# A Runge-Kutta scan beside a feed-forward net: the remainders of the stages as linear forms with precomputed coefficients

**Profile.** One profiled execution on the slowest core, in us unless ns is written; L12 is line 12 of the kernel. 1 busy time (PEld: TensorE's weight loads), 2 busy tenths in 40 slices (PEclk: granted clock), 3 DMA queues, 4 the chain that ended last, 5 costly groups with the idle time before them and its releaser, 6 DMA issues.

```text
span 364.8 us, 9985 instructions
## 1 busy us (share of the span) xinstructions
PE 297.8 (82%) x2711; PEld 159.9 (44%) x2711; DVE 313.3 (86%) x1330; ACT 181.3 (50%) x696; POOL 223.1 (61%) x650
## 2 busy tenths in 40 slices
PE   3235486787788988998899989998899889999994
PEld 2123332344344544454444545454455444555452
DVE  2888999999999989998999989998999899996560
ACT  4657665765464554545444544545454545453230
POOL 3888877776676766676577656765667557740000
PEclk9999998889989999999999999999999999999999
DMA  6994761402531222422333233322221213327343
GB/s 162 245 256 112 218 229 26 120 2 65 109 60 36 46 54 42 54 54 43 58 58 58 43 58 58 58 43 47 48 52 37 60 29 57 58 55 106 58 69 78
DMA packets 83326, 28.43 MB, mean 78 GB/s; under 512 B 76866, under 2 KB 82788, under 8 KB 83300
## 3 DMA queue, kind: packets, MB, share of 16 engines
q1 hardware_dynamic: 83300, 28.13, 37.2%
HBM read 12.39 MB, written 1.05 MB: 37 GB/s over the span
## 4 chain that ended last, share of the span: by engine, by line
DVE 58%; issue 16%; PE 10%; POOL 6%; ACT 3%; DMA 2%; DVEq 1%; SPq 1%; POOLq 0%; ACTq 0%
DVE hid L755 12%; DVE base L658 8%; DVE hid L765 8%; DVE cubic L634 4%; PE ps_gate L860 3%; DVE slope L626 3%; PE ps_up L860 3%; PE ps_out L897 2%; DVE qdp L652 2%; DVE y L666 2%; DVE pk L642 2%; DVE q_raw L669 2%; DVE dsum L650 2%; DVE q_new L674 2%; DVE wd L695 2%
## 5 line engine op out<-in xcount | busy, mean ns | idle before, releaser
L897 PE MATMUL ps_out<-wd,hidT 128*128 128x512 f16 x224 | 77.7, 381 | 0.7 <-DMA hidT<-hid 0.7
L755 DVE SCALAR_TENSOR_TENSOR hid<-ps_up,comb,silu 128x96 f32<-128x96 f32 (+2 forms) x288 | 68.7, 297 | 6.4 <-issue 3.3
L852 PE MATMUL ps_scan<-th_lo,coup_hi 128*128 128x32 f16 x256 | 43.7, 184 | 35.9 <-POOL th_lo L401 35.2
L502 ACT ACTIVATE th_hi<-y 128x64 f16<-128x64 f32 x96 | 24.4, 254 | 93.3 <-DVE y L666 93.3
L847 PE MATMUL ps_scan<-th_hi,coup_hi 128*128 128x32 f16 x256 | 46.2, 183 | 20.4 <-ACT th_hi L502 15.2
L899 PE MATMUL ps_out<-wd,hidT 128*128 128x256 f16 x224 | 61.2, 273 | 0.0
L765 DVE TENSOR_TENSOR hid<-hid 128x256 f16<-128x256 f32 x112 | 48.6, 466 | 8.1 <-ACT hid L556 8.1
L401 POOL TENSOR_TENSOR th_lo<-th,th_hi 128x64 f16<-128x64 f32 x128 | 47.1, 368 | 9.5 <-ACT th L503 6.3
L847 PEld LDWEIGHTS ps_scan<-th_hi,coup_hi 128*128 128x128 f16 x256 | 25.8, 101 | 53.8 <-ACT th_hi L502 39.7
L848 PE MATMUL ps_scan<-th_hi,coup_hi 128*128 128x32 f16 x256 | 44.8, 178 | 0.0
L850 PE MATMUL ps_scan<-th_hi,coup_lo 128*128 128x32 f16 x256 | 44.8, 178 | 0.0
(11 more groups left out here) (114 smaller groups left out, 808.5 us busy)
## 6 DMA issues: line engine op xcount, KB each, us to landing
stage_g<-in_L_ffn_w_gate_dram SPq DMA_DIRECT2D x8, 384.0 KB, 5.5
stage_u<-in_L_ffn_w_up_dram SPq DMA_DIRECT2D x8, 384.0 KB, 6.5
stage_d<-in_L_ffn_w_down_dram SPq DMA_DIRECT2D x4, 768.0 KB, 6.3
out_dram<-x_tok SPq DMA_DIRECT2D x32, 32.0 KB, 1.6
x_tok<-in_x_dram SPq DMA_DIRECT2D x4, 224.0 KB, 6.0
hidT<-hid SPq DMA_TRANSPOSE x56, 3.1
stage_g<-in_L_ffn_ws_gate_dram SPq DMA_DIRECT2D x2, 256.0 KB, 4.1
stage_u<-in_L_ffn_ws_up_dram SPq DMA_DIRECT2D x2, 256.0 KB, 3.0
```

Source lines behind the costliest of these rows:

```text
L755: last = stt(out=hid[:, g % HS, a:b], in0=up_bank(g)[:, a:b], scalar=CSCALE if e is None else comb[:, e:e + 1], in1=silu_slot(g)[:, a:b], ...
L852: mm(acc, coup_hi[:, 0, to], th_lo[:, 0, :], start=False, stop=False)
L897: mm(ps_out[:, :], hidT[:, g, i, :], wd[:, tile, :, :].rearrange("p a h -> p (a h)"), start=(g == 0 and i == 0), stop=False, skip_group_ch ...
```

**Old kernel.**

| what | before |
|---|---|
| median of 3 runs | 366.47 us (366.24 to 366.53) |
| the profiled execution, its own time | 366.65 us |
| its span | 364.8 us |
| granted clock of TensorE, mean | 0.986 |
| busy: TensorE, VectorE | 297.8 us (82%), 313.3 us (86%) |
| busy: ScalarE, GpSimd | 181.3 us (50%), 223.1 us (61%) |
| chain that ended last | VectorE 58%, issue 16%, TensorE 10%, GpSimd 6%, ScalarE 3% |

**Computes.**

```python
def derivative(q, p, drive, coupling, bias):
    i_couple = tanh(q) @ coupling.T
    dq = q - q ** 3 / 3.0 - p + drive + i_couple + bias
    dp = EPSILON * (q + ALPHA - BETA * p)
    return dq, dp

def rk4_step(q, p, drive, coupling, bias):
    dq1, dp1 = derivative(q, p, ...)
    dq2, dp2 = derivative(q + 0.5 * DT * dq1, p + 0.5 * DT * dp1, ...)
    dq3, dp3 = derivative(q + 0.5 * DT * dq2, p + 0.5 * DT * dp2, ...)
    dq4, dp4 = derivative(q + DT * dq3, p + DT * dp3, ...)
    q_next = clip(q + DT / 6.0 * (dq1 + 2 * dq2 + 2 * dq3 + dq4), -CLAMP, CLAMP)
    p_next = clip(p + DT / 6.0 * (dp1 + 2 * dp2 + 2 * dp3 + dp4), -CLAMP, CLAMP)
    return q_next, p_next
# scan over 32 steps: q is [32 rows, 256]; every q_next is kept (1024 tokens of 256)

def ffn(h):                                    # all 1024 tokens
    shared = silu(h @ ws_gate) * (h @ ws_up) @ ws_down          # width 512
    probs = softmax(h @ router_w)              # 32 experts, the best 4, weights made to sum to 1
    hmid = silu(einsum('th,ehi->eti', h, w_gate)) * einsum('th,ehi->eti', h, w_up)   # 32 x 96
    return shared + einsum('eti,te,eih->th', hmid, combine, w_down)

out = x + ffn(scan(cond, cond, drive=x, coupling, bias))
```

**Modification.** All four stages' remainders, and the next p, are written as linear forms of q, p, the drive and the stage arguments, with coefficients worked out in Python. ScalarE makes the scaled copies: four of p, four of q, three of the second argument and two of the third, in place of three copies in a step before. GpSimd adds them in wide operations (`mixed` over 4x64 elements a partition, `p_part` over 3x64, `mixed2` over 2x64): it has 10 operations in a step where it had 20. VectorE goes from 23 to 17 operations in a step: `cubic`, `base` and the new argument in each stage, `x_third`, `x_last`, `p_raw`, the new p's clip and q's clip. The new p (`p_now`) is ready before the last coupling product is joined, not after it; ScalarE scales it behind the net's work of stage `k == 3`, and GpSimd's sums of it stand ahead of its work for the next stage. The copy of the next chunk's drive moves one stage earlier.

Declarations of tiles and semaphores, and the removed body of `sums`, are cut.

```diff
@@ -43,10 +43,23 @@
 
 DT, EPS, ALPHA, BETA, CLAMP = 0.01, 0.08, 0.7, 0.8, 20.0
 CQ = [DT / 2, DT / 2, DT, DT / 6]
-CP = [v * EPS for v in CQ]
 PSHIFT = ALPHA / BETA
-PY = [v * DT / 2 for v in CP]
-PP = [-v * BETA for v in CP]
+
+
+LEAK = EPS * BETA * DT / 2
+GAIN = EPS * DT / 2 * DT / 2
+P2_Q, P2_P = GAIN, 1 - LEAK
+P3_Q, P3_P = -LEAK * P2_Q, 1 - LEAK * P2_P
+P4_Q, P4_P = -2 * LEAK * P3_Q, 1 - 2 * LEAK * P3_P
+LAST = (1 - LEAK) / 3
+NEXT_Q = (P2_Q + 2 * P3_Q) / 3 + LAST * P4_Q
+NEXT_P = (P2_P + 2 * P3_P - 1) / 3 + LAST * P4_P
+NEXT_Y2 = 2 * GAIN / 3 - 2 * LAST * LEAK * GAIN
+NEXT_Y3 = 2 * LAST * GAIN
+NEXT_Y4 = GAIN / 3
+BY_P = [P2_P, P3_P, P4_P, NEXT_P]
+BY_Q = [1 - P2_Q, 0.5 - P3_Q, -1 - P4_Q, NEXT_Q]
+CUBE = [3.0, 3.0, 3.0, 3.0 + 6 / DT]
 
 WSCALE = 16.0
 CSCALE = 1.0 / WSCALE / 16.0
...
@@ -390,62 +407,49 @@
                 nc.gpsimd.affine_select(out=m[:, :], in_=m[:, :], compare_op=ALU.not_equal, fill=1.0, base=0,
                                         pattern=[[-1, P]], channel_multiplier=1).then_inc(ident_ok, 1)
 
+            add, sub = ALU.add, ALU.subtract
+            tt = nc.gpsimd.tensor_tensor
+
+            def p_parts(c, s):
+
+                done = c * SPC + s
+                d = drive_now[:, :, s, :]
+                pool.wait_ge(p_now_ok, done + 1)
+                tt(d_less_p[:, :, :], d, p_now[:, :, :], sub).then_inc(dlp_ok, 1)
+                pool.wait_ge(p_by_ok, 4 * (done + 1))
+                tt(p_part[:, 0:3, :, :], d[:, None, :, :].to_broadcast([P, 3, NH, B]), p_by[:, :, :, :], sub)\
+                    .then_inc(p_part_ok, 1)
+
             def sums(c, s, k):
                 n, done = c * STG + 4 * s + k, c * SPC + s
-                add, sub = ALU.add, ALU.subtract
-                tt = nc.gpsimd.tensor_tensor
-                q, d = arg(s, 0), drive_now[:, :, s, :]
 
                 def tanh_low():
                     pool.wait_ge(th_ok, n + 1)
                     tt(th_lo[:, :, :], th[:, :, :], th_hi[:, :, :], sub).then_inc(th_lo_ok, 1)
 
...
                 if k == 0:
+                    pool.wait_ge(y_ok, n + 1)
+                    pool.wait_ge(dlp_ok, done + 1)
+                    tt(x_first[:, :, :], arg(s, 0), d_less_p[:, :, :], add).then_inc(x_first_ok, 1)
+                tanh_low()
+                if k == 0:
+                    pool.wait_ge(q_by_ok, 4 * (done + 1))
+                    pool.wait_ge(p_part_ok, done + 1)
+                    tt(mixed[:, :, :, :], q_by[:, :, :, :], p_part[:, :, :, :], add).then_inc(mixed_ok, 1)
+                elif k == 1:
+                    pool.wait_ge(y2_by_ok, 2 * (done + 1))
+                    pool.wait_ge(mixed_ok, done + 1)
+                    tt(mixed2[:, :, :, :], mixed[:, 2:4, :, :], y2_by[:, :, :, :], add).then_inc(mixed2_ok, 1)
+                elif k == 2:
+                    pool.wait_ge(y3_by_ok, 2 * (done + 1))
+                    pool.wait_ge(mixed2_ok, done + 1)
+                    tt(p_most[:, :, :], mixed2[:, 1, :, :], y3_by[:, 1, :, :], add).then_inc(p_most_ok, 1)
+                else:
+                    if s == SPC - 1:
+                        pool.wait_ge(drive_now_ok, c + 1)
+                        p_parts(c + 1, 0)
                     else:
+                        p_parts(c, s + 1)
 
             def q_low(c, s):
                 n = c * SPC + s + 1
@@ -468,6 +472,8 @@
             nc.gpsimd.memset(logit[:, :], LOW).then_inc(consts_ok, 1)
             nc.gpsimd.memset(drive[:, NC - 1, :, :, :], 0.0).then_inc(consts_ok, 1)
 
+            pool.wait_ge(drive_ok, NH)
+            p_parts(0, 0)
             chunk(0)
             with pool.Fori(1, NC) as c:
                 chunk(c)
@@ -503,17 +509,28 @@
                 nc.scalar.activation(th[:, :, :], arg(s, k), ACT.Tanh).then_inc(th_ok, 1)
                 nc.scalar.activation(sq[:, :, :], arg(s, k), ACT.Square).then_inc(sq_ok, 1)
 
-            def new_p(c, s):
-
-                act.wait_ge(p_clip_ok, c * SPC + s)
-                nc.scalar.activation(p0_weighed[:, :, :], p_clip[:, :, :], ACT.Copy, scale=(1 + PP[0]) / 3).then_inc(p0_weighed_ok, 1)
-                nc.scalar.activation(pk[:, 0, :, :], p_clip[:, :, :], ACT.Copy, scale=1 / 3).then_inc(p0_ok, 1)
-
-            def weigh_p3(c, s):
-
-                act.wait_ge(pk_ok, 3 * (c * SPC + s + 1))
-                nc.scalar.activation(p3_weighed[:, :, :], pk[:, 3, :, :], ACT.Copy, scale=1 + 3 * PP[3])\
-                    .then_inc(p3_weighed_ok, 1)
+            def scaled(to, of, by):
+                return nc.scalar.activation(to, of, ACT.Copy, scale=by)
+
+            def p_scaled(done):
+
+                act.wait_ge(p_now_ok, done + 1)
+                for j in range(4):
+                    to = p_by[:, j, :, :] if j < 3 else p_part[:, 3, :, :]
+                    scaled(to, p_now[:, :, :], BY_P[j]).then_inc(p_by_ok, 1)
+
+            def y_scaled(c, s, k):
+
+                if k == 0:
+                    for j in range(4):
+                        scaled(q_by[:, j, :, :], arg(s, 0), BY_Q[j]).then_inc(q_by_ok, 1)
+                elif k == 1:
+                    scaled(y2_lag[:, :, :], arg(s, 1), -2 * GAIN).then_inc(y2_lag_ok, 1)
+                    scaled(y2_by[:, 0, :, :], arg(s, 1), 1 + 2 * LEAK * GAIN).then_inc(y2_by_ok, 1)
+                    scaled(y2_by[:, 1, :, :], arg(s, 1), NEXT_Y2).then_inc(y2_by_ok, 1)
+                elif k == 2:
+                    scaled(y3_by[:, 0, :, :], arg(s, 2), (2 - 2 * GAIN) / 3).then_inc(y3_by_ok, 1)
+                    scaled(y3_by[:, 1, :, :], arg(s, 2), NEXT_Y3).then_inc(y3_by_ok, 1)
 
             def q_high(c, s):
                 act.wait_ge(y_ok, 4 * (c * SPC + s + 1) + 1)
@@ -574,10 +591,8 @@
                         tanh(c, s, k)
                         if first(c) and i == 0:
                             drive_of(0)
-                        if k == 0 and not (first(c) and s == 0):
-                            new_p(c, s)
-                        elif k == 3:
-                            weigh_p3(c, s)
+                            p_scaled(0)
+                        y_scaled(c, s, k)
                         if k == 0 and s > 0:
                             q_high(c, s - 1)
                     if ffn and i == 0:
@@ -593,6 +608,8 @@
                         ffn_work(c - 2, SCALAR[i + STG])
                     if ffn:
                         ffn_work(c - 1, SCALAR[i])
+                    if scan and k == 3:
+                        p_scaled(c * SPC + s + 1)
 
             chunk(0, True, False, HIGH_PIECES[0])
             chunk(1, True, True, HIGH_PIECES[1], before=False)
@@ -611,52 +628,44 @@
             dve.wait_ge(cond_mm, 1)
             c0 = ps_coupled
             nc.vector.tensor_copy(q_new[:, :, SPC - 1, :], c0).then_inc(y_ok, 1)
-            ts(p0_weighed[:, :, :], c0, -PSHIFT, DT / 2 * (1 + PP[0]), ALU.add, ALU.mult).then_inc(p0_weighed_ok, 1)
-            ts(pk[:, 0, :, :], c0, -PSHIFT, DT / 2, ALU.add, ALU.mult).then_inc(p0_ok, 1)
+            ts(p_now[:, :, :], c0, -PSHIFT, DT / 2, ALU.add, ALU.mult).then_inc(p_now_ok, 1)
             dve.wait_ge(coup_hi_ok, 1)
             stt(out=coup_lo[:, :, :], in0=ps_gate[0][:, :].rearrange("p (n m) -> p n m", n=NH), scalar=WSCALE,
                 in1=coup_hi[:, :, :], op0=ALU.mult, op1=ALU.subtract).then_inc(coup_lo_ok, 1)
 
             def before_coupling(c, s, k):
                 n, done = c * STG + 4 * s + k, c * SPC + s
-                yk, q = arg(s, k), arg(s, 0)
-                dve.wait_ge(y_ok, n + 1)
-                if k in (1, 2):
-                    dve.wait_ge(pk_ok, 3 * done + k)
-                    stt(out=slope[:, :, :], in0=pk[:, k, :, :], scalar=-BETA * 2 / DT, in1=yk,
-                        op0=ALU.mult, op1=ALU.add).then_inc(slope_ok, 1)
-                if k == 2:
-
-                    dve.wait_ge(qd_ok, 2 * done + 2)
-                    stt(out=qdp[:, 2, :, :], in0=pk[:, 2, :, :], scalar=-2.0, in1=qd_full[:, :, :],
-                        op0=ALU.mult, op1=ALU.add).then_inc(qdp_ok, 1)
                 dve.wait_ge(sq_ok, n + 1)
-                stt(out=cubic[:, :, :], in0=sq[:, :, :], scalar=-3.0, in1=yk, op0=ALU.add, op1=ALU.mult)\
+                stt(out=cubic[:, :, :], in0=sq[:, :, :], scalar=-CUBE[k], in1=arg(s, k), op0=ALU.add, op1=ALU.mult)\
                     .then_inc(cubic_ok, 1)
+                if k == 1:
+                    dve.wait_ge(y2_lag_ok, done + 1)
+                    dve.wait_ge(mixed_ok, done + 1)
+                    stt(out=x_third[:, :, :], in0=mixed[:, 1, :, :], scalar=2.0, in1=y2_lag[:, :, :],
+                        op0=ALU.mult, op1=ALU.add).then_inc(x_third_ok, 1)
+                elif k == 2:
+                    dve.wait_ge(y3_by_ok, 2 * done + 1)
+                    dve.wait_ge(mixed2_ok, done + 1)
+                    stt(out=x_last[:, :, :], in0=mixed2[:, 0, :, :], scalar=1 / 3, in1=y3_by[:, 0, :, :],
+                        op0=ALU.mult, op1=ALU.add).then_inc(x_last_ok, 1)
```

(83 more changed lines are left out.)

**Effect.** New time over old: 0.953, so faster.

The changed kernel takes 348.77 us (348.73 to 350.68) beside 366.5 us (366.24 to 366.64): a ratio of 0.953 (0.9497 to 0.9562), 17.7 us less. The profiled execution has a span of 346.6 us where it was 364.8.

What follows compares the result with a forecast made beforehand. The prediction took VectorE to bound the kernel where the change acts. From 366.5 us it took 40 us for VectorE's removed operations and gave back 16 us for ScalarE and TensorE: 343 us, between 333 and 357.

Steps and rivals of the forecast that it cites:

- VectorE bounds the kernel: Where the change acts, VectorE was taken as the limit: busy 313.3 us of 364.8, with TensorE at 297.8 us.
- A removed operation is worth its place in the chain, 1.2 us a step, 40 us in all: Six VectorE operations fewer a step: 0.7 us for the last stage's two, 0.14 us for each other four; 40 us in all.
- the last stage's two dependent operations, `dsum` and `qdp`: VectorE's dependent pair in a step's last stage, claimed to hold 0.36 and 0.37 us, about 0.7 us a step.
- The forecast's list of what goes: VectorE a step: `slope`, `pk` from two stages, another `pk`, two `qdp`, `dsum` go; `x_third`, `x_last`, `p_raw` come in.
- 0.5 us a step off for ScalarE and TensorE, 16 us: Gain lost as TensorE, 82% busy, becomes next limit and ScalarE's ten more copies a step stand ahead of net work: 16 us.
- The way to a slower kernel: At each step's end, ScalarE's four p copies and GpSimd's wide sum delay the next tanh: 51 us, 377 us; slower 0.09.

**Why the time fell by 17.7 us, and why the forecast of 343 us was near but high in its gain.**

**The main cause is less work on VectorE, together with less work on GpSimd beside it.** The change took 51.2 us of busy time from VectorE, 313.3 to 262.1 us. Six operations fewer in each of 32 steps are the larger part: with six operations a step put back on VectorE alone the kernel took 368.8 us in place of 348.8, with VectorE busy 35.7 us longer. The other 15.5 us (51.2 - 35.7) went although the number of VectorE's operations was the same. GpSimd's 650 operations had become 364 there. That this is the reason for the 15.5 us is argued and not shown, since the six put back do not meet GpSimd's operations as the removed ones did, and the change also reordered VectorE's other operations.

GpSimd's part is shown from the other side. With ten short GpSimd operations a step put back, all behind the tanh's low half of their stage, the kernel took 367.9 us, and VectorE was busy 282.6 us in place of 262.1 with no operation more. One of its operations on two SBUF inputs went from a median of 213 ns to 334, and the one that reads PSUM stayed at 225. But in the same run low halves also started later, behind the extra operations, and TensorE waited 35.6 us for them in place of 25.7. How the 19.1 us divide between the two ways was not measured.

Either side put back takes all or nearly all of the gain away (about 2 us were left in the mildest case, with three of the ten ahead of the low half), so the two are not parts to be added. The new form also has a price: with VectorE's six operations back it is 2.1 us slower than the kernel before, though GpSimd's work is still the lighter one.

The Trainium skill, "SBUF — State Buffer", section "Who interferes with whom", says that a VectorE instruction with two SBUF inputs contends with a GpSimd instruction that reads SBUF, and one with at most one SBUF input outside the two-port modes does not. The trace agrees: 334 and 225 ns, beside GpSimd's subtractions from SBUF.

**VectorE bounds the kernel: supported, though not as the only limit.** The forecast read this from 86% busy, 58% of the chain, and the other engines' smaller shares. Six operations a step put back cost 20.0 us for 35.7 us of busy time. That was measured in the changed kernel; in the kernel before no run took work from VectorE alone.

**A removed operation is worth its place in the chain, 1.2 us a step, 40 us in all: this is the term that was mis-sized.** Measured by putting them back, the six are worth 20.0 us, 0.63 us a step. Two reasons show in the traces. The first is that the sum priced each operation as if VectorE stayed the limit until all six were gone. It did not. VectorE now waits 18.0 us for coupling products (0.3 us in all before), 9.4 us for the square (0.8 before) and 12.4 us for the net's high halves (8.1 before).

The second is that the last stage's two dependent operations, `dsum` and `qdp`, were priced at 0.36 and 0.37 us from one step that is not typical. In the kernel before they have medians of 219 and 228 ns:

```profile
L650 DVE TENSOR_TENSOR dsum<-dsum,dq x32: 210/219/355, 13.6 to 322.5; 128x64 f32<-128x64 f32 x32
L652 DVE SCALAR_TENSOR_TENSOR qdp<-dsum,q_new x32: 225/228/366, 13.9 to 322.7; 128x64 f32<-128x64 f32 x32
```

From the start of `dsum` to the start of `base` the pair held 0.77 to 0.79 us in 8 steps and 0.50 to 0.56 in the other 24, 0.58 in the mean. In the step that was read, `dsum` started at 226.43 and `qdp` at 226.82 us, beside these of GpSimd:

```profile
226.38 0.32 POOL L443 TENSOR_TENSOR psum<-psum,pk 128x64 f32<-128x64 f32 x1
226.78 0.32 POOL L445 TENSOR_TENSOR psum<-psum,pk 128x64 f32<-128x64 f32 x1
```

So about 0.15 us of the 0.73 was not what the pair costs in a mean step, and what was read as the price of dependence was probably in part that of GpSimd's sums at the same time; no run moves these sums alone. The last stages were the right place to look: stages 2 and 3 became 0.22 and 0.46 us shorter, and with the six operations back 0.21 and 0.25 us of that went. (The forecast's list of what goes also leaves out `p_three`; its count of six is right.)

**0.5 us a step off for ScalarE and TensorE, 16 us: the kind is supported, the size unproven.** The step lost 0.13 us in stage 0, where GpSimd's wide sum of p, `x_first` and the low half stand in a row. With three quarters of the columns left out of one of three terms of the gate and up products, which the output then lacks, a chunk had an estimated 4.5 us less of TensorE's work. Of that only 1.4 us came through: the kernel took 337.0 us, and TensorE waited 32.5 us in place of 25.7 for the low half. So TensorE is a part of the new limit and not the whole of it. How the rest divides between ScalarE's ten more copies and the way once round the loop of the scan was not measured.

**GpSimd's halved list was given no value in the forecast.** It was counted as an engine with room, 61% busy. Ten operations put back on it cost 15.6 to 19.1 us, so that is the step left out. A gain of 23.5 us was forecast and one of 17.7 came. Part of that nearness is luck: a term of this size was missing on one side, and VectorE's operations were priced at twice their worth on the other.

**The way to a slower kernel, four copies and a wide sum of p at each step's end for 1.6 us a step: the delay came, but mostly out of sight.** In the median of the last 16 steps the first low half now starts 1.18 us after the new q is there, where it was 0.51, and the wide sum is one of the two operations ahead of it. In the step of 223 us the new q ended at 223.28, the wide sum started at 223.64 and the low half at 224.46. TensorE had work of the net until 224.21 and the high half's products behind it, and then waited 0.37 us:

```profile
223.02 0.26 DVE L683 TENSOR_SCALAR q_new<-q_raw 128x64 f32<-128x64 f32 x1
224.21 0.18 PE L849 MATMUL ps_scan<-th_hi,coup_hi 128*128 128x32 f16 x1
224.83 0.19 PE L854 MATMUL ps_scan<-th_lo,coup_hi 128*128 128x32 f16 x1 [0.37 <-POOL th_lo L428]
```

Stage 0 grew by 0.13 us. With the copies and the wide sum moved behind the next tanh the kernel was 4.2 us slower than the changed one: TensorE waited 8.0 us less for the low half, and 5.2 and 5.5 us more for the tanh's high half and the tokens' low half.

**The order on GpSimd by itself is not the cause.** The changed kernel takes the low half first in stages 1 to 3. The kernel before with only that order took 376.8 us, 10.1 us more, as VectorE then waited for GpSimd's sums. The changed kernel without that order was not run.

**What to carry to other kernels.**

Before you price the work taken from an engine by its rows, ask what it will wait for once it is faster; in this loop of four engines 35.7 us of VectorE's busy time were worth 20.0. Count an engine's work also by what it does to its neighbour: ten short GpSimd operations a step cost 19.1 us, about as much as six of VectorE's own. Before a row is taken as a price, look at the median of its line and at what ran beside it. And test a two-sided change by putting back each side alone, since the pieces need not add up.

**What was not expected of the hardware.**

In the run with ten more GpSimd operations behind the low half, VectorE's 282 operations of 128x64 in fp32 on two SBUF inputs that had GpSimd at work beside nearly all of their length took 0.30 us in the mean, from 0.21 up, and the 18 that had none took 0.21. One line went from a median of 213 ns to 334, and a row of three started 0.26 us apart in place of 0.13. With one input in PSUM such an operation took 225 ns in both kernels. A wide GpSimd sum is cheaper than its parts: 0.31 us for 64 elements a partition, 0.59 for 192 and 0.73 for 256, as these lines of the changed kernel show.

```profile
223.64 0.59 POOL L420 TENSOR_TENSOR p_part<-drive_now,p_by 128x192 f32<-128x192 f32 x1 [0.41 <-ACT p_part L513]
224.19 0.32 POOL L433 TENSOR_TENSOR x_first<-q_new,d_less_p 128x64 f32<-128x64 f32 x1
224.46 0.31 POOL L428 TENSOR_TENSOR th_lo<-th,th_hi 128x64 f16<-128x64 f32 x1
224.73 0.73 POOL L438 TENSOR_TENSOR mixed<-q_by,p_part 128x256 f32<-128x256 f32 x1
```

That is an estimated 0.42 / 192 = 2.2 ns an element of a partition and 0.17 us fixed (0.31 - 64 x 2.2 ns).
